# Layer 1's scores on the two halves of the array's rows, later loads on ScalarE's queue, new places

## What was changed

The keys of layer 1 lose the zeros: `kb1` holds one group of heads on rows 0 to 63 and the other on rows 64 to 127, and so do the queries. Each product contracts 48 (or 50) rows of one half; products of the two halves alternate and write to different banks. One call now does a pair of groups: it waits for both banks and reports both full. The loads of later rows, of the scales and of the 4-bit weights move from SyncE's to ScalarE's queue, and the rows 1 to 7 come in three groups instead of one load. Three calls of `keep_busy` (two products of 128x512 each, whose results nobody reads) are new. The two fills of `kz1` with zeros become one fill of `kb1` with ones. The lists of bank uses and of every engine's calls have new orders throughout.

```diff
+HALF = P // 2
+GROUP_OF = (0, 1, 2, 2, 3, 3, 3, 3)
...
-        kz1 = sb("kz1", [P, 2, KV1 // 2, ROWS, P], BF16)
+        kb1 = sb("kb1", [P, KV1 // 2, ROWS, P], BF16)
...
-            def queries_in(r, s):
-                sp.wait_ge(xq_out[QUERY_PART[s]], 16 * (r + 1))
+            def queries_in(r, part, half):
+                sp.wait_ge(xq_out[part], 16 * (r + 1))
...
+                first, n = QUERY_PART.index(part), QUERY_PART.count(part)
+                to = qt1[r % 2][half * HALF + first * HD1:half * HALF + (first + n) * HD1].rearrange("p h t -> p (h t)")
+                sp.dma_start(to, xq_dram[r, part, half].rearrange("(o d h) t -> o d (h t)", o=1, d=HD1).broadcast_to(
+                    [n, HD1, NH1 // 2 * P])).then_inc(xq_in[r % 2], 16)
...
-            def rows_in(r):
-                sp.dma_start(x_all[:, 1:ROWS, :], x[1:ROWS].rearrange("r p d -> p r d")).then_inc(x_in, 16)
-                sp.dma_start(ct_all[:, 1:ROWS, :], ctxt[1:ROWS].rearrange("r p t -> p r t")).then_inc(ct_in, 16)
...
+            def rows_in(r, n):
+                first, last = GROUP_OF.index(n), GROUP_OF.index(n) + GROUP_OF.count(n)
+                act.dma_start(x_all[:, first:last, :], x[first:last].rearrange("r p d -> p r d")).then_inc(x_in[n], 16)
+                act.dma_start(ct_all[:, first:last, :], ctxt[first:last].rearrange("r p t -> p r t")).then_inc(ct_in[n], 16)
...
-                if s == "N":
-                    u, j = k // 2, 2 * (k % 2)
-                    src = src.rearrange("p (j g k) -> p j g k", j=2, g=2)
-                    dst = nmax[s][:, j:j + 2, 2 * u:2 * u + 2]
...
-                v.tensor_reduce(dst, src, AX_X, ALU.max, negate=True).then_inc(near.done(key, r), 1)
+                v.tensor_reduce(nmax[s][:, :, k], src.rearrange("p (j k) -> p j k", j=4), AX_X, ALU.max, negate=True).then_inc(near.done(key, r), 1)
...
+            def keep_busy(r, n):
+                key = ("W", n)
+                pe.wait_ge(spare_ready, 1)
+                wait_free(pe, pv, key, 0)
+                for _ in range(2):
+                    last = m.matmul(pv.bank(key, 0)[:], spare[:, 0:P], spare[:], start=True, stop=True)
+                last.then_inc(pv.done(key, 0), 1)
...
-                    for jj in range(2):
-                        j = 2 * (k % 2) + jj
-                        last = m.matmul(to[:, jj * 2 * P:(jj + 1) * 2 * P], qt1[r % 2][0:rows, 4 * u + j, :], kz1[0:rows, :, u, r, :],
...
+            def natural_n(r, u):
+                keys = [("N", "nat", 2 * u + half) for half in range(2)]
+                for key in keys:
+                    wait_free(pe, near, key, r)
...
+                for j in range(4):
+                    for half in range(2):
+                        terms = slice(half * HALF, half * HALF + TERMS * HD1)
+                        last = m.matmul(near.bank(keys[half], r)[:, j * P:(j + 1) * P], qt1[r % 2][terms, 4 * u + j, :], kb1[terms, u, r, :],
                                         start=True, stop=True)
...
+                last.then_inc(near.full, 2)
...
-                if s == "B":
-                    u, half, rows = k // 2, k % 2, 2 * TERMS * HD1 + 4
-                    last = m.matmul(to[:], kz1[0:rows, half, u, r, :], qt1[r % 2][0:rows, 4 * u:4 * u + 4, :], start=True, stop=True)
...
+            def shifted_b(r, u):
+                wait_past(pe, exp_ready, far.at(("B", 2 * u + 1), r) - 1)
+                if u == 0:
+                    pe.wait_ge(mx_in["B"][r % 2], 32 * (r // 2 + 1))
+                for half in range(2):
+                    terms = slice(half * HALF, half * HALF + TERMS * HD1 + 2)
+                    last = m.matmul(far.bank(("B", 2 * u + half), r)[:], kb1[terms, u, r, :], qt1[r % 2][terms, 4 * u:4 * u + 4, :], start=True,
+                                    stop=True)
+                last.then_inc(far.full, 2)
```

More of the change, by code:

```diff
@@ L475, in _ @@
-            keys_queries_in(4, 3)
-            maxima_out("A", 3)
+            keys_queries_out(4, 2)
+            keys_queries_in(4, 0)
+            keys_queries_in(4, 3)
+            keys_queries_in(4, 1)
+            maxima_out("A", 3)
+            keys_queries_in(4, 2)
+            keys_queries_in(4, 4)
+            keys_queries_in(4, 5)
+            maxima_in("A", 3)
+            keys_queries_out(5, 2)
+            context_in(0, 0)
+            keys_queries_out(5, 0)
+            keys_queries_in(5, 1)
@@ L477, in _ @@
+            keys_queries_out(5, 1)
+            keys_queries_in(5, 0)
+            maxima_out("A", 4)
+            keys_queries_in(5, 5)
+            maxima_in("A", 4)
+            keys_queries_out(6, 0)
+            keys_queries_out(6, 1)
+            keys_queries_in(5, 2)
+            keys_queries_in(5, 4)
+            keys_queries_in(5, 3)
             context_in(0, 1)
             queries_out(0, 0)
-            maxima_in("A", 3)
-            keys_queries_in(4, 0)
-            keys_queries_in(4, 2)
@@ L493, in _ @@
+            queries_out(0, 2)
+            keys_queries_in(6, 5)
+            queries_in(0, 2, 0)
+            queries_in(0, 2, 1)
+            queries_in(0, 1, 1)
+            keys_queries_in(6, 2)
+            keys_queries_in(6, 3)
+            keys_queries_out(7, 2)
+            keys_queries_out(7, 0)
+            keys_queries_in(6, 4)
+            keys_queries_in(6, 1)
+            keys_queries_in(6, 0)
             queries_out(1, 0)
-            keys_queries_out(5, 0)
+            maxima_out("A", 5)
@@ L593, in _ @@
-            queries_in(6, 0)
-            maxima_in("B", 5)
+            queries_out(6, 1)
+            queries_out(6, 2)
+            maxima_out("B", 5)
+            queries_in(6, 0, 1)
+            queries_in(6, 0, 0)
+            queries_in(6, 1, 0)
+            queries_in(6, 2, 1)
+            queries_in(6, 1, 1)
+            queries_in(6, 2, 0)
+            maxima_in("B", 5)
+            maxima_out("B", 6)
+            store(1)
+            maxima_in("B", 6)
+            queries_out(7, 1)
@@ L722, in _ @@
             causal(0, 3)
-            layernorm_rstd("P", 5)
-            layernorm_rstd("A", 0)
             causal(1, 0)
             causal(1, 1)
+            layernorm_rstd("P", 6)
             causal(1, 2)
+            layernorm_rstd("A", 0)
             causal(1, 3)
+            expert_rows(0)
             router_weights(0)
+            causal(2, 0)
+            causal(2, 1)
+            values(0)
+            causal(2, 2)
+            layernorm_rstd("P", 7)
             hidden_weighed(0, 0)
+            layernorm_rstd("A", 1)
@@ L756, in _ @@
             hidden_weighed(2, 1)
+            layernorm_rstd("A", 3)
             hidden_weighed(2, 2)
-            layernorm_rstd("A", 3)
-            causal(4, 1)
-            causal(4, 2)
             layernorm_rstd("M", 2)
-            causal(4, 3)
+            layernorm_rstd("A", 4)
+            causal(5, 0)
+            causal(5, 1)
+            causal(5, 2)
+            causal(5, 3)
             router_weights(3)
-            layernorm_rstd("A", 4)
             hidden_weighed(3, 0)
+            values(1)
@@ L766, in _ @@
             hidden_weighed(3, 1)
+            causal(6, 0)
+            router_weights(4)
+            causal(6, 1)
+            values(2)
+            causal(6, 2)
             hidden_weighed(3, 2)
+            causal(6, 3)
+            layernorm_rstd("M", 3)
             layernorm_rstd("B", 0)
-            layernorm_rstd("M", 3)
-            router_weights(4)
-            causal(5, 0)
-            with_bias(0)
             hidden_weighed(4, 0)
-            values(2)
-            causal(5, 1)
+            layernorm_rstd("A", 5)
@@ L789, in _ @@
-            causal(6, 3)
-            hidden_weighed(5, 0)
-            values(4)
-            hidden_weighed(5, 1)
+            causal(7, 1)
+            hidden_weighed(5, 0)
+            hidden_weighed(5, 1)
+            causal(7, 2)
+            values(4)
+            with_bias(1)
+            causal(7, 3)
             hidden_weighed(5, 2)
             layernorm_rstd("B", 2)
+            layernorm_rstd("M", 5)
             layernorm_rstd("A", 6)
-            layernorm_rstd("M", 5)
+            with_bias(2)
@@ L812, in _ @@
             hidden_weighed(7, 0)
             hidden_weighed(7, 1)
+            with_bias(3)
             hidden_weighed(7, 2)
+            layernorm_rstd("B", 4)
+            values(5)
+            values(6)
+            layernorm_rstd("M", 7)
             with_bias(4)
-            values(6)
-            layernorm_rstd("B", 4)
-            layernorm_rstd("M", 7)
             layernorm_rstd("B", 5)
-            values(7)
             with_bias(5)
             layernorm_rstd("B", 6)
+            values(7)
@@ L873, in context_high @@
             def context_high(r):
-                act.wait_ge(ct0_in, 16)
-                act.wait_ge(ct_in, 16)
+                for n in range(4):
+                    act.wait_ge(ct_in[n], 16)
```

(543 more changed lines are left out.)

1237 lines of the change are left out of this document (447 added, 790 removed), and 126 rows, old and new, of tables (FAR, NEAR, PV, WORK).

## The program it belongs to

```python
def _L1_xattn_ref(q, k, v):            # q: normalised x (8,128,256); k = v = ctx_512 (8,128,64)
    H, KV = 32, 8;  D = E // H;  G = H // KV          # D = 8, G = 4
    qh = q.reshape(B, S, KV, G, D).transpose(0, 2, 3, 1, 4)
    kh = k.reshape(B, S, KV, D).transpose(0, 2, 1, 3)
    vh = v.reshape(B, S, KV, D).transpose(0, 2, 1, 3)
    scores = jnp.einsum('bkgsd,bktd->bkgst', qh, kh) / math.sqrt(D)
    weights = jax.nn.softmax(scores, axis=-1)
    out = jnp.einsum('bkgst,bktd->bkgsd', weights, vh)
    return out.transpose(0, 3, 1, 2, 4).reshape(B, S, E)

x = x + _L0_xattn_ref(_layernorm(x), ctx_512, ...)
x = x + _L0_ffn_ref(_layernorm(x), ...)
x = x + _L1_xattn_ref(_layernorm(x), ctx_512, ctx_512)
x = x + _L1_ffn_ref(_layernorm(x), ...)
```

## Baseline

| | before |
|---|---|
| time, median of 3 | 327.88 us (325.22 to 330.37) |
| profiled execution's own time | 326.71 us |
| span of its profile | 324.8 us |
| TensorE busy with products | 292.7 us (90%), 2576 products |
| VectorE, ScalarE, GpSimd busy | 210.2, 134.5, 102.5 us |
| granted TensorE clock, mean | 0.974 |
| share of TensorE in the chain that ended last | 83% |

### Its profile

The page is one execution under the profiler, slowest core; times in us unless marked ns, Lnnn a source line. Parts: engine busy times, 40 slices in busy tenths (PEclk is TensorE's granted clock), DMA queues, the critical chain, the costliest instruction groups (busy, mean ns, idle before and its releaser), DMA issues.

```text
span 324.8 us, 7467 instructions
## 1 busy us (share of the span) xinstructions
PE 292.7 (90%) x2576; PEld 230.1 (71%) x2576; DVE 210.2 (65%) x715; ACT 134.5 (41%) x315; POOL 102.5 (32%) x231
## 2 busy tenths in 40 slices
PE   3489476999689999999998999999999999999985
PEld 2365254896487787767875788878869787687784
DVE  6665926668748887889797867774676473553130
ACT  2141132424333345654454544554354345635621
POOL 2250030536714347304462235235432230021010
PEclk9999997599979999999999999999999999999999
DMA  7997799827530056033033030002003002100000
GB/s 232 224 174 151 205 228 207 186 65 203 118 96 0 3 135 155 19 85 78 1 91 88 23 88 6 4 18 55 26 0 93 21 0 55 41 17 8 16 18 16
DMA packets 33464, 26.38 MB, mean 81 GB/s; under 512 B 23428, under 2 KB 29668, under 8 KB 33332
## 3 DMA queue, kind: packets, MB, share of 16 engines
q1 hardware_dynamic: 31428, 23.12, 29.7%
q10 hardware_dynamic: 2000, 2.79, 2.9%
HBM read 19.51 MB, written 6.36 MB: 80 GB/s over the span
## 4 chain that ended last, share of the span: by engine, by line
PE 83%; DMA 8%; DVE 3%; issue 2%; POOL 1%; ACT 1%; SPq 1%; DVEq 0%; POOLq 0%
PE ps_work L1809 16%; PE ps_work L1949 14%; PE ps_pv L1906 9%; PE ps_work L1989 9%; PE ps_near L1858 5%; PE ps_far L1882 5%; DMA kq<-mxA_dram 3%; PE ps_near L1915 3%; PE ps_work L1838 3%; PE ps_far L1886 3%; DMA mxA_dram<-mtA 2%; PE ps_near L1809 2%; PE ps_near L1865 2%; DMA x_all<-in_x_dram 2%; PE ps_work L1796 2%; PE ps_work L1832 2%
## 5 line engine op out<-in xcount | busy, mean ns | idle before, releaser
L862 ACT ACTIVATE pt<-ps_far 128x512 f32<-128x512 f32 x96 | 55.6, 599 | 54.3 <-PE ps_far L1886 27.6
L1268 DVE TENSOR_REDUCE nmaxN<-ps_near 128x4 f32<-128x512 f32 x64 | 42.8, 684 | 16.1 <-PE ps_near L1858 15.7
L1906 PE MATMUL ps_pv<-pt,va 128*32 128x128 f32 x768 | 35.8, 286 | 0.0
L1264 DVE CUSTOM_DVE_ANT_0 ps_near<-ps_near,maskq 128x128 f32<-128x128 f32 x128 | 32.9, 325 | 4.2 <-PE ps_near L1865 4.2
L669 POOL TENSOR_TENSOR suhid<-suhid,wb 128x256 f32<-128x256 f32 x24 | 19.8, 834 | 38.0 <-DVE suhid L1386 20.1
L1989 PE MATMUL ps_work<-xht,upw 128*128 128x128 f32 x256 | 31.3, 277 | 0.5 <-ACT xht L871 0.5
L1989 PEld LDWEIGHTS ps_work<-xht,upw 128*128 128x128 f32 x256 | 29.8, 192 | 1.4 <-ACT xht L871 0.9
L1809 PE MATMUL ps_work<-dnw,ups_sb 128*128 128x256 f32 x128 | 29.2, 381 | 1.7 <-issue 1.7
L1949 PE MATMUL ps_work<-xht,wg_sb 128*128 128x128 f32 x192 | 28.0, 292 | 0.0
L1906 PEld LDWEIGHTS ps_pv<-pt,va 128*32 128x32 f32 x768 | 17.1, 110 | 14.9 <-issue 11.2
L702 POOL TENSOR_SCALAR_AFFINE_SELECT pt<-pt 128x512 f32<-128x512 f32 x32 | 20.0, 637 | 24.2 <-ACT pt L862 24.1
(11 more groups left out here) (146 smaller groups left out, 509.3 us busy)
## 6 DMA issues: line engine op xcount, KB each, us to landing
kq<-kq_dram SPq DMA_DIRECT2D x32, 128.0 KB, 3.5
kq_dram<-kqp SPq DMA_DIRECT2D x24, 128.0 KB, 2.7
qt<-xq_dram SPq DMA_DIRECT2D x48, 64.0 KB, 2.2
kq<-kq_dram SPq DMA_DIRECT2D x32, 64.0 KB, 2.9
xq_dram<-xqp SPq DMA_DIRECT2D x24, 64.0 KB, 1.7
upq_sb<-in_upq_dram SPq DMA_DIRECT2D x1, 1024.0 KB, 5.3
ups_sb<-in_ups_dram SPq DMA_DIRECT2D x4, 256.0 KB, 4.5
dns_sb<-in_dns_dram SPq DMA_DIRECT2D x2, 512.0 KB, 7.6
```

Source lines behind the costliest of these rows:

```text
L862: a.activation(pt_of(key, r)[:], heads(far.bank(key, r)[:], P), ACT.Exp, scale=float(HD0 if s == "A" else HD1) ** -0.5).then_inc(exp_ready, 1)
L1264: last = v.tensor_tensor_reduce(out=src[:, j * P:(j + 1) * P], in0=src[:, j * P:(j + 1) * P], in1=maskq[:], op0=ALU.add, op1=ALU.max, scal ...
L1268: v.tensor_reduce(dst, src, AX_X, ALU.max, negate=True).then_inc(near.done(key, r), 1)
L1906: last = m.matmul(pv.bank(use, r)[j * PVW:(j + 1) * PVW, (k % 4) * P:(k % 4 + 1) * P], value, pt_of(key, r)[:, j, :], start=True, stop=Tru ...
```

## Forecast, written ahead of the run

The prediction took TensorE to bound the kernel where the change acts: 327.9 - 10 (halves) - 4 (row 1) + 1.3 (fill products) + 2 (paired banks), about 317 us; 4 us for early waits made it 313, range 302 to 326.

## Timing with the edit

New time over old: 1.1244, so slower.

The changed kernel takes 368.31 us (median of 4 runs, 364.65 to 368.95) against 327.88 us: a ratio of 1.1244 with a 95% interval of 1.1149 to 1.1338. It is 40 us slower. The profiled execution took 364.65 us, with a span of 362.9 us.

What follows compares the result with a forecast made beforehand.

Steps and rivals of the forecast that it cites:

- TensorE bounds the kernel, so its saving comes off the end: Middle of the kernel: TensorE busy 39.96 and 38.71 of 40 us, so its saving shortens the kernel until VectorE takes over.
- The two halves run at once, 10 us: Layer 1's score products: both passes cost half, 14 us less, counted as 10 because 256 weight loads replace 128.
- Waiting for both banks of a pair, 2 us: Score pairs: each waits for both banks, so TensorE and VectorE alternate less smoothly; 2 us charged.
- Row 1 comes earlier, 4 us: At the start: row 1 waits for one seven-row load of 7.11 us; in groups it comes about 4 us earlier.
- The new places close early waits, 4 us: Early in the kernel: the new places may close some of the waits, 4 us less.
- The way to slower that the prediction called the strongest: Halves not at once, paired banks idling TensorE 0.4 us at 64 pairs, 26 us: near 350 us; slower overall 0.11.

## Looking back

### Why the prediction was wrong

The prediction was 313 us, faster; measured was 368.31 us, slower by 40.4 us. The main cause is the form of layer 1's query loads. The change brings a part's two or three copies with one load that repeats its source, instead of one load for each 16 rows. These loads keep few DMA engines busy (2.5 of 16 on average while the last of them run, against 6.9 before) and land late: for seven of the eight rows of x 4.2 to 5.3 us after the last issue, where a load landed 2.2 us after its issue before. For the first row it was 10.7 us, beside loads of weights that the change had moved there. TensorE, which was busy without a gap there, waits for them 27.7 us in all, 11.9 us of it at the first row. With eight-row loads without repetition put in their place, and nothing else, the changed kernel took 339.75 us, 28.6 us less, and the first row's wait fell to 2.4 us; with the repeating loads put alone into the kernel before, that took 366.19 us instead of 327.42, and 362.75 us at the least. The Trainium skill, page "DMA: Bandwidth & Descriptors", section "Rules for kernel authors", states of an outermost dimension smaller than 16 that "a leading zero-stride broadcast of c copies" confines the whole DMA to at most c engines; the traces agree, with a share of 15.5% of 16 engines for loads of up to three copies.

The waits seem to cost more than their own length, since TensorE's granted clock falls with the longest of them. Windows of the changed kernel before, during and after the longest wait (length, busy us, clock, DMA share, GB/s):

```profile
100.00:117.80 17.80, 17.70 (x146) 14.29 (x145) 14.01 (x53) 6.54 (x17) 7.66 (x18) 0.95 0.61 112
117.80:129.70 11.90, 0.01 (x2) 0.04 (x3) 0.06 (x1) 0.86 (x2) 1.49 (x4) 0.69 0.81 183
129.70:150.00 20.30, 19.40 (x128) 14.43 (x129) 12.48 (x52) 3.64 (x8) 2.96 (x5) 0.68 0.22 43
```

TensorE does 0.01 us of work in 11.9 us, and in the 20 us after it runs at 0.68 of its clock, a mixture of its two levels of 2.4 and 1.2 GHz. Over the whole kernel the mean clock fell from 0.974 to 0.934, and the busy time grew by 3.2 us although there are fewer columns to do. With the loads that do not repeat, the mean clock is 0.949 and the busy time 292.1 us: of the 26.4 us between the spans of these two profiles 22.6 are idle time and 3.8 busy time. The clock was not changed by itself, so its share stays an inference.

Step by step:

- *TensorE bounds the kernel, so its saving comes off the end.* This is the step that failed. It was true of the kernel before (39.96 of 40 us busy) and was carried over to a kernel whose transfers the change had rewritten. No term of the sum spoke of the query loads, though the diff showed their new form; the price left out was 28.6 us.
- *The two halves run at once, 10 us.* The mechanism was right: the two products of a pair start 3 ns apart, and with both on the same half the kernel with plain loads took 355.28 us instead of 339.75. Against the kernel before, the size is smaller: a pair's two calls occupied 0.46 and 0.44 us before and 0.33 and 0.32 us after (medians to the next product), 0.25 us at each of 32 pairs, 8 us. The change of height, told behind this list, takes back a part of that too.
- *Waiting for both banks of a pair, 2 us.* About the right order. In the changed kernel the paired first pass waits 0.9 and 0.8 us on VectorE, and other calls wait 0.9, 0.4 and 0.2 us on the maxima, 1.5 us in all against 0.6 before. What of this is due to the pairing was not tried alone. The way to slower that the prediction called the strongest, idle paired banks and halves that do not run at once, is not what happened.
- *Row 1 comes earlier, 4 us.* Its transposed rows start at 10.63 instead of 13.71 us. But this is lost again: the first pass of layer 0's second row starts at 36.78 instead of 32.23 us, behind a wait of 5.8 us on its keys and queries, of which the kernel before has none there.
- *The new places close early waits, 4 us.* Wrong. In its first 60 us TensorE is idle for 20.9 us before, for 21.4 us after, and for 21.7 us with plain loads, so the early waits did not close. With plain query loads the kernel is still 1.0443 of the one before, some 12 us, in spite of the halves' saving. TensorE is then idle for 44.4 us in all (336.5 less 292.1) against 32.1, at a mean clock of 0.949 against 0.974. The largest waits that the kernel before does not have are three on layer 0's keys and queries, 9.5 us, and three on layer 1's queries, 5.3 us. Earlier loads of the weights did not change the median (339.65 us), nor do twelve query loads cost the kernel before anything (1.0025). What remains is mainly the new order of the calls with the row loads in groups; neither was tried alone, and which places carry the 12 us stays open.

The prediction took 10 us instead of 14 for the halves because of the extra weight loads. The rows show another cost. Going over from products of the full height to those of half the height, or back, delays the next start by about 0.1 us. Rows of the kernel before, and then of the kernel after:

```profile
229.74 1.06 PE L1949 MATMUL ps_work<-xht,wu_sb 128*128 128x128 f32 x8
230.63 0.38 PE L1882 MATMUL ps_far<-qt,kz 100*128 100x512 bf16 x1
230.85 0.28 PE L1966 MATMUL ps_work<-wt,sele 128*128 128x128 bf16 x2
```

```profile
161.63 0.40 PE L1887 MATMUL ps_near<-kb,qt 48*128 48x128 bf16 x8 [1.55 <-DMA qt<-xq_dram]
161.96 1.16 PE L1978 MATMUL ps_work<-xht,wg_sb 128*128 128x128 f32 x8
162.96 1.06 PE L1978 MATMUL ps_work<-xht,wu_sb 128*128 128x128 f32 x8
163.95 0.39 PE L1914 MATMUL ps_far<-qt,kb 50*128 50x512 bf16 x2
```

The eight full products on `wu_sb` take 0.99 us to the start of the shifted score products (line 1914) instead of 0.89. The first pass (line 1887) takes 0.33 us to the full products behind it, instead of the 0.23 us that it takes to products of half the height. The delay behind is in the 8 us, the one ahead is not: 40 of the 51 stretches of score products follow products of the full height, which takes back about 4 us. As an estimate 4 to 6 us are left, since 13 of the 64 calls are followed by score products and have no delay behind.

### What to carry to other kernels

When a change rewrites how an operand reaches its engine, put the transfer into the sum beside the products: form, number of engines, and when it must land. A load that repeats its source by a leading zero-step dimension saves issues and can cost several times that in landing: for a row of x, six loads with copies were issued in 3.5 us and twelve plain ones in 4.1 us, while the landing after the last issue took 5.1 us with the six and 1.9 us with the twelve. Repeat it by separate loads, and look at the share of the DMA engines while it runs. An engine that is busy without a gap has no slack for a transfer on its path, and a long wait there may be paid again in the clock that follows. Products of half the height are best put next to each other: here each change of height delayed the next start by about 0.1 us.

### What the runs showed of the hardware

- In the changed kernel the granted clock averaged 0.68 in the 20 us after an 11.9 us wait of TensorE, and was 0.95 in the 18 us ahead of it. The Trainium skill, page "TensorE: Matmul & The Clock Gate", section "HAM oscillation — how this bites in real kernels", describes such a fall after waits for transfers; the trace agrees.
- Half-height products (48 or 50 rows) on the same half of the array take as long as full ones one after another, and the change of height costs extra. With both products of a pair on one half it was 0.44 us for two of 512 columns where the next ones were of half the height as well, as for two calls of one each on 100 rows before, and 0.53 us where another kind followed.
- A full-height float32 product of 128 columns is followed by the next full-height one after 0.11 us and by a half-height one after 0.21 us; two half-height products of 512 columns, one on each half, are followed by half-height ones after 0.23 us and by others after 0.32 us. What TensorE does in that tenth of a microsecond the traces do not show.
